# First low-rank pass of a group moved next to the second pass of the group ahead

## What was changed

The first pass of a group is no longer issued behind its last chunk, but at `j == 2`, right behind the second pass of the group ahead. At that point chunks 0 and 1 are summed already, and the pass adds to them; chunks 2 and 3 are not begun, so the pass opens their sums (`start=True` for banks 2 and 3), and their matmuls no longer do (`start` is false from `j == 2` on). ScalarE therefore waits for the end of the base matmuls (`base_mm`) instead of the end of the first pass. The very first group keeps its old order. In the first group of every later stage there is no second pass at that place, and the first pass stands there alone.

```diff
-                def low_rank(g, w, first):
+                def low_rank(g, w, first, opens=()):
+
                     for j in range(4):
                         r = slice(32 * j, 32 * j + 32)
                         i = e.matmul(P[g % 2][:, j * 512:(j + 1) * 512], w[r, (g % NG) * 128:(g % NG + 1) * 128],
-                                     lr[r, :], start=False, stop=True, tile_position=(32 * j, 0),
+                                     lr[r, :], start=j in opens, stop=True, tile_position=(32 * j, 0),
                                      skip_group_check=True)
                     i.then_inc(l1_mm if first else l2_mm, 1)
...
                             if g and j == 2:
                                 e.wait_ge(u1_done, gg)
                                 low_rank(gg - 1, Bst2, False)
+                            if gg and j == 2:
+                                low_rank(gg, Bst1, True, (2, 3))
                             for kc in range(KC):
                                 c = fc * 1024 + kc * 128
                                 i = e.matmul(P[g % 2][:, j * 512:(j + 1) * 512], WiT[:, c:c + 128],
-                                             x[:, kc * T:(kc + 1) * T], start=(kc == 0), stop=(kc == KC - 1))
+                                             x[:, kc * T:(kc + 1) * T], start=(kc == 0 and (gg == 0 or j < 2)),
+                                             stop=(kc == KC - 1), skip_group_check=True)
...
                         if gg == 0:
                             prelude(0, 5)
-                        else:
-                            low_rank(gg, Bst1, True)
...
-                        e.wait_ge(l1_mm, gg + 1)
                         if gg:
+                            e.wait_ge(base_mm, gg + 1)
                             e.wait_ge(m1_done, gg)
+                        else:
+                            e.wait_ge(l1_mm, 1)
                         e.activation(u1[:], P[g % 2][:], AF.Relu).then_inc(u1_done, 1)
```

## What the kernel has to compute

```python
def _L0_ffn_ref(x, Wg, bg, Wi, Wo, A, B):     # TOP_K = 2, E = 4 experts, R = 4
    logits = jnp.einsum('bsd,ed->bse', x, Wg) + bg
    scores = jax.nn.softmax(logits, axis=-1)
    topv, topi = jax.lax.top_k(scores, TOP_K)
    w = jnp.sum(jax.nn.one_hot(topi, E, dtype=x.dtype) * topv[..., None], axis=-2)
    base = jnp.einsum('bsd,fd->bsf', x, Wi)
    lora_low = jnp.einsum('bsd,erd->bser', x, A)
    lora = jnp.einsum('bser,efr->bsef', lora_low, B)
    h = jax.nn.relu(base[:, :, None, :] + lora)
    expert_out = jnp.einsum('bsef,df->bsed', h, Wo)
    return jnp.einsum('bse,bsed->bsd', w, expert_out)

xn = _layernorm(x, axis=-1)
s = _L0_attn_ref(xn, ...)                     # projections, scan over time, output projection
g = _silu(_L0_ffn_ref(xn, ...))
x = x + s * g
```

## Where the time went without the edit

| what | value |
|---|---|
| time, median of 3 runs (lowest to highest) | 1771.23 us (1771.22 to 1771.84) |
| time of the profiled execution | 1771.94 us |
| its span on the slowest core | 1770.4 us (cores: 1765.7 to 1770.4) |
| TensorE busy | 1732.3 us (98%) |
| VectorE busy | 971.8 us (55%) |
| ScalarE busy | 451.5 us (26%) |
| granted clock of TensorE, share of full speed | 0.995 to 0.997 on all cores |
| chain of work that ended last: TensorE | 97% |
| of it the matmuls with WiT (L469) / the low-rank passes (L391) | 25% / 2% |

### One profiled run, no edit

The page is one execution under the profiler, slowest core; times in us unless marked ns, Lnnn a source line. Parts: engine busy times, 40 slices in busy tenths (PEclk is TensorE's granted clock), DMA queues, the critical chain, the costliest instruction groups (busy, mean ns, idle before and its releaser), DMA issues.

```text
span 1770.4 us, 25993 instructions; the slowest of 8 cores (1765.7 to 1770.4 us)
## 1 busy us (share of the span) xinstructions
PE 1732.3 (98%) x9152; PEld 762.6 (43%) x9152; DVE 971.8 (55%) x1259; ACT 451.5 (26%) x703; POOL 47.3 (3%) x88
## 2 busy tenths in 40 slices
PE   3999999999999999999999999999999999999998
PEld 1344444444444444444444544444444444444443
DVE  3631732714506317327135077777868695959595
ACT  1222222222222222222222122232313131313130
POOL 5000000000000000000002100000000000000000
PEclk9999999999999999999999999999999999999999
DMA  9992021021021020210258771203040404040302
GB/s 176 181 176 78 24 72 36 13 84 36 13 78 31 19 78 25 74 34 13 72 114 160 125 149 71 97 32 136 1 167 1 167 1 167 1 154 14 119 25 96
DMA packets 46239, 137.63 MB, mean 78 GB/s; under 512 B 5536, under 2 KB 5664, under 8 KB 43040
## 3 DMA queue, kind: packets, MB, share of 16 engines
q1 hardware_dynamic: 30816, 100.79, 16.2%
q0 software_dynamic: 15296, 35.18, 12.4%
HBM read 129.18 MB, written 41.94 MB: 97 GB/s over the span
## 4 chain that ended last, share of the span: by engine, by line
PE 97%; DMA 2%; DVE 1%; issue 0%; POOL 0%; ACT 0%; SPq 0%; DVEq 0%; ACTq 0%; POOLq 0%
PE ps L545 26%; PE ps L512 25%; PE ps L469 25%; PE ps L578 12%; PE ps L391 2%; PE ps L556 2%; DMA Bst<-b_stk 1%; PE ps L417 1%; PE ps L355 1%; DMA gt<-x 0%; PE ps L405 0%; PE ps L434 0%; PE ps L426 0%; PE ps L380 0%; PE ps L369 0%; PE ps L382 0%
## 5 line engine op out<-in xcount | busy, mean ns | idle before, releaser
L545 PE MATMUL ps<-xnT,W_in 128*128 128x512 bf16 x2048 | 467.8, 380 | 0.0
L469 PE MATMUL ps<-xnT,WiT 128*128 128x512 bf16 x2048 | 466.4, 381 | 1.2 <-DVE vv L904 0.8
L512 PE MATMUL ps<-WoT,hw 128*128 128x512 bf16 x2048 | 450.0, 379 | 0.0
L512 PEld LDWEIGHTS ps<-WoT,hw 128*128 128x128 bf16 x2048 | 197.6, 98 | 234.2 <-issue 3.6
L469 PEld LDWEIGHTS ps<-xnT,WiT 128*128 128x128 bf16 x2048 | 191.9, 98 | 244.1 <-issue 31.2
L545 PEld LDWEIGHTS ps<-xnT,W_in 128*128 128x128 bf16 x2048 | 189.3, 98 | 238.8 <-issue 29.0
L898 DVE TENSOR_TENSOR hw<-u,w1r 128x2048 bf16<-128x2048 bf16 x64 | 78.4, 1225 | 318.2 <-ACT u L674 318.2
L578 PE MATMUL ps<-W_out,ych 128*128 128x512 bf16 x1024 | 223.5, 379 | 0.0
L674 ACT ACTIVATE u<-ps 128x2048 bf16<-128x2048 f32 x64 | 120.1, 1877 | 262.9 <-PE ps L391 262.9
L904 DVE SCALAR_TENSOR_TENSOR vv<-ps,w2r 128x2048 bf16<-128x2048 f32 x64 | 146.6, 2290 | 18.2 <-PE ps L391 17.9
L578 PEld LDWEIGHTS ps<-W_out,ych 128*128 128x128 bf16 x1024 | 100.2, 98 | 119.2
(11 more groups left out here) (87 smaller groups left out, 662.6 us busy)
## 6 DMA issues: line engine op xcount, KB each, us to landing
xnT<-xnT SPq DMA_DIRECT2D x16, 1024.0 KB, 6.0
g_scr<-gt SPq DMA_DIRECT2D x64, 256.0 KB, 2.0
gld<-g_scr SPq DMA_DIRECT2D x32, 512.0 KB, 3.8
xl<-x SPq DMA_DIRECT2D x32, 512.0 KB, 4.7
out<-xl SPq DMA_DIRECT2D x32, 512.0 KB, 2.9
xld<-x SPq DMA_DIRECT2D x30, 512.0 KB, 5.8
WiT<-wi_t POOLq DMA_DIRECT2D x32, 256.0 KB, 32.5
WoT<-wo_t POOLq DMA_DIRECT2D x8, 1024.0 KB, 78.2
```

The costliest lines, as they stand in the source:

```text
L469: i = e.matmul(P[g % 2][:, j * 512:(j + 1) * 512], WiT[:, c:c + 128], x[:, kc * T:(kc + 1) * T], start=(kc == 0), stop=(kc == KC - 1))
L512: i = e.matmul(bank(u), hw[:, fc * T + p * 128:fc * T + (p + 1) * 128], WoT[:, h * 16384 + fc * 512:h * 16384 + (fc + 1) * 512], start=(fc ...
L545: i = e.matmul(bank(XZ[q % 3]), W_in[:, c:c + 128], x[:, kc * T:(kc + 1) * T], start=(kc == 0), stop=(kc == KC - 1))
```

## Measured

Run time went down by 0.54%.

The changed kernel takes 1762.16 us (median of four runs), the kernel before 1771.43 us (median of four). The ratio is 0.9946, with a 95% interval of 0.9928 to 0.9964: faster by 0.5%.

What follows compares the result with a forecast made beforehand. The prediction took TensorE to bound the kernel where the change acts. Joins saving 14.6 us less 4 us of waits (3 for VectorE, 1 for ScalarE) gave 10.6 us, so 1760.6 us, between 1756 and 1766.

Steps and rivals of the forecast that it cites:

- TensorE bounds these stages: In the low-rank groups TensorE is busy for 98% of the span, alternating without a wait between 16 base matmuls and one pass.
- joined passes save only if the second streams right behind the first: At each of 56 joins, a second pass streaming right behind the first saves 0.26 us, 14.6 us in all.
- a join saves 0.26 us, 14.6 us in all: Joining two low-rank passes saves 0.26 us of changing between full and 32-row matmuls, in 56 groups: 14.6 us.
- the price of a base matmul: In the groups a base matmul takes 0.2135 us, 16 take 3.42, leaving 0.47 us for a pass.
- TensorE waits 0.1 us for it, 28 of them, 3 us: In groups with statistics, VectorE's 0.37 us of slack is used up: waits of about 0.1 us in 28 groups, 3 us.
- ScalarE is late for the last second pass of a stage: At the end of the groups ScalarE ends just before the pass among the down matmuls: maybe 0.1 us per stage, 1 us.
- 14.6 - 4 = 10.6 us: Whole kernel: 14.6 us saved by joins less 4 us of new waits gives 10.6 us, so 1760.6 us.
- if the second pass's weights can't load during the first: Rival at the joins: each saves only about 0.14 us, 8 us in all, without the waits: about 1763; no own chance given.
- the strongest way to a slower kernel: At the joins, shared row groups make four matmuls take 0.85 us instead of 0.21: 1792 us; chance of slower 0.05.

## Afterwards

### Why the prediction was right, and where its terms were off

The main cause, with its number: when TensorE goes from full 128-row matmuls to the 32-row matmuls of a low-rank pass and back, which is called a stop here, it loses about 0.22 us on top of the pass's own 0.216 us. The kernel before did that twice in a group, the changed kernel does it once, in 56 groups. That is 56 x 0.217 = 12.2 us; 2.4 us of it went into new waits, and 9.8 us are left between the first and the last low-rank pass (908.0 us before, 898.2 after, on the same core). That this and nothing else in the change made the gain is shown by a run that kept the earlier release of ScalarE and the opening of sums by the pass, but put eight base matmuls between the two passes: it took 908.8 us from first to last pass, and 1772 to 1773 us in all, like the kernel before.

That it is the change of shape is also in line with a rule. The Trainium skill says under "TensorEngine Tiling (Array Packing)", Key Properties, that changing the tiling mode, not just the tile, drains TensorE. The traces fit this: the first low-rank matmul starts 0.31 us after the last full one, and the first full one 0.31 us after the last pass (171.67 to 171.98 and 172.21 to 172.52 us in the changed kernel), where full matmuls in a run are 0.216 us apart, and the stop's extra price of about 0.22 us doesn't depend on whether 4, 8 or 12 matmuls stand in it. Whether the draining itself costs this time or the weight loads, which don't start ahead of a change, no run here separates.

Point by point:

- Said: TensorE bounds these stages, and joined passes save only if the second streams right behind the first. Right. A stop of one pass takes 0.33 us to the next base matmul (one with WiT), of two 0.54, and with a third pass issued in it 0.76.
- Said: a join saves 0.26 us, 14.6 us in all. The mechanism was right, the size too large: it measured 0.217 us, 12.2 us in all. The mis-sized step was the price of a base matmul. It was taken as 0.2135 us; the traces show 0.216 (32 full matmuls in a row take 6.91 us). The difference of over 0.002 us for each of the 16 matmuls between two stops had been booked as changing over.
- Said: in groups in which VectorE also makes the layer norm's statistics for the next stage, TensorE waits 0.1 us for it, 28 of them, 3 us. The mechanism was right, the count too high. Each wait is 0.075 us, and there are 18: three in each of stages 1 to 6. Of the four groups with statistics in a stage, the second doesn't wait: it stands right behind one that did, and VectorE is ahead by that wait (it ends 3.40 us after the base matmuls resume in the first, 3.32 in the second). In the first stage VectorE is done some 0.2 us sooner (it had 0.58 us of slack there before the change, against 0.37), and the last stage has no statistics. With 0.14 us more lost in the first stage and 0.21 us in one group of stage 5, both of them not forecast, the sum is 1.7 us. A run in which VectorE's statistics read half of the features had none of the 0.075 us waits.
- Said: ScalarE is late for the last second pass of a stage, 0.1 us in each, 1 us. Right: 2.34 us instead of 2.26 for the ten matmuls with WoT ahead of it, 0.08 x 8 = 0.6 us, and gone in a run in which twelve stood there.
- Said: 14.6 - 4 = 10.6 us, 1760.6 us, between 1756 and 1766. Measured: 12.2 - 2.4 = 9.8 us in the stages and 1762.2 us. The gain was taken 2.4 us too large and the waits 1.6 us too large; that these nearly cancel, so that the time came out within 2 us, is luck. The rest up to the measured 9.3 us is the start of the slowest core: its first low-rank pass stood at 50.2 us in the profiled execution before and at 50.8 us in the one after. Nothing ahead of that pass was edited, and its start differs between the cores of one execution by 3.7 to 4.5 us, so this part isn't put down to the change.
- Said as a rival: if the second pass's weights can't load during the first, a join saves only 0.14 us, the waits don't arise, about 1763 us. The measured 1762.2 us lies nearer to that than to the 1760.6 us, so the time alone doesn't decide. The trace does: all eight weight loads of a stop stand within 0.12 us at its start, a join saved 0.217 us, and the waits did arise.
- Said as the strongest way to a slower kernel: the second pass shares the row groups of the first, and its four matmuls run one by one, 1792 us. It didn't come: they stream side by side, 0.21 us for the four.

### What to carry to other kernels

In this kernel small-tile matmuls among full ones cost 0.22 us for each stop on top of 0.216 us for each pass, and only the first of these can be saved by moving them: count the changes of shape in the order of TensorE's work, and bring passes together that may stand together, if need be by letting the small pass open the sum (here that cost nothing). Price a run of matmuls by its measured pitch in the trace (a long unbroken run divided by its count), since an error of 1% in it counts once for each matmul and lands in whatever is left over. And when the bounding engine gets faster in a tight rotation of buffers, write down each partner's slack first: here 0.37 us of VectorE's became waits of 0.075 us. Such a wait gives the partner the same time for the next round, so here the round right behind a wait had none; waits of this kind can't simply be multiplied by the number of rounds.

### What was not expected of the hardware

- A base matmul of 512 columns comes every 0.216 us in every trace, where the forecast took 0.2135. The granted clock of 0.995 makes 0.001 us of the difference, by an estimate from these two numbers; the rest stays open.
- A third pass in a stop costs the same 0.216 us as the second one: 56 more passes, 224 matmuls, in the time of the kernel before.
- VectorE paused once for 0.31 us ahead of an operation in stage 5 of the changed kernel, with nothing in the trace that it waited for. TensorE then waited 0.19 us for it by the timeline, below. The stage took 0.35 us longer than its neighbours. It isn't chance: all eight cores show the same 0.35 us, and the same stage is longer by 0.13 us in the kernel before (on all eight cores too) and by 0.21 in the runs with the passes apart and with a third pass. Only the kernel whose statistics read half of the features doesn't have it. What the pause is stays open.

```profile
663.00 2.29 DVE L908 SCALAR_TENSOR_TENSOR vv<-ps,w2r 128x2048 bf16<-128x2048 f32 x1 [0.31 <-issue]
...
665.43 3.61 PE L472 MATMUL ps<-xnT,WiT 128*128 128x512 bf16 x16 [0.19 <-DVE vv L908]
```
